# Places in the groups by a running count instead of sixteen matrix products

## The chip, the cores and the metric

The kernel runs on one core of one Trainium2 chip. The metric is the device time of the whole program in microseconds, lower is better. Engines are TensorE (PE), VectorE (DVE), ScalarE (ACT), GpSimd (POOL) and SyncE (SP, which here only issues DMAs); each works through its own queue in order, and they wait for each other by semaphores.

## The reference

Inputs: x (128 graphs of 128 nodes, 128 features), adj (128 x 128 x 128), weights of a graph layer and of eight experts.

```python
def gnn(x):      h = layer_norm(x) * gamma + beta
                 return x + relu((adj @ h) @ W_rel + b_rel + h @ W_root)
def ffn(x):      idx = top_k(x @ Wg + bg, 2)           # two of eight experts for each token, weight 1 each
                 y_e = gelu(x @ W1[e] + b1[e]) @ W2[e] + b2[e]
                 return sum of y_e over the two chosen experts
x = x + gnn(layernorm(x))
x = x + ffn(layernorm(x))
```

## The kernel before

The work has two stages. The graph stage takes the 128 graphs in 32 units of 4 (`UB`). For each unit it transposes adj and the normalised x, makes the products of the layer, adds, takes the second layer norm's statistics and the gates of 8 experts. A token's two experts make one of 28 groups (`NG`). A token is then scattered by GpSimd (one indirect DMA of 128 rows for each graph, L480) to a row of a DRAM table that is sorted by group; rows wait for that in 8 buffers (`ROWS_DEEP`, units). The chunk stage walks over that table in 92 chunks of 128 or 256 rows, each of one group, so that a chunk needs the weights of two experts alone, and scatters the results to their places in the output (L489).

The change sits where a token's row number is worked out, once for each pair of units (8 graphs, `PB`), 16 times in all. On VectorE `top2` finds the two experts in 12 small steps and gives a `code`. `mark` (L839) compares the code with the 28 codes: `onehot`, 8 x 28 values in bf16 for each partition. TensorE adds into a PSUM tile `ps_r` (8 x 28 for each partition), which holds from the start, by an f32 product (L1277), the first row number of each group, and is never cleared. `ranks` (L1206, L1209) adds eight products: with a strict triangle for the tokens ahead in the same graph, with ones for those of the graphs ahead. `ranks_of_own` (L844) multiplies `ps_r` with `onehot` and `positions` (L849) sums over the groups: a row number for each token. Then `counts` (L1216, L1218) adds eight more products, after which each of the eight slices holds the base plus all tokens so far; the next pair starts from there. Semaphore `s_cnt` tells that this is done: `mark` of the next pair waits for it, and so do the tables of chunks: `early_table` (L787) after 11 pairs and `late_table` (L869) after all 16.

The order of the work is written out by hand, for each engine. TensorE's loop at n = 1 to 32 issues, in this order: root(n-2), back(n-3), transposes of z(n-1), conv(n-2), `ranks` for even n from 6, `counts` for odd n from 7, transposes of adj(n), products(n-1). VectorE runs `slot(n)` for n = 0 to 33: copies of products(n-2) (L664, L665), statistics of unit n (L672), sums and statistics of unit n-3 (L695, L703), between them the steps of `top2` (begun in odd n, ended in even n); in even n from 6 `mark` stands after the sums and `ranks_of_own` with `positions` at the end; `means2` (L710) copies four means to the row, near the end of each slot. ScalarE normalises, copies transposes out of PSUM and takes square roots; its last step for a unit is `stds2` (L511). So 13 pairs (0 to 12) go through the loop in full; pair 13 is marked and ranked in slot 32, and pairs 14 and 15 come after the loop, among the first chunks of the next stage (`prepare`, `low_part` and `finish` on VectorE, `up` and `down` on TensorE). SyncE loads x and adj four units ahead; the chunk rows come from the sorted table once their scatters have landed.

Of the kernel before, what the change touches and what calls it, by code (L numbers as in the profile page):

```python
# [20 lines left out]
BF16 = mybir.dt.bfloat16  # L21
# [6 lines left out]
P = 128  # L28
# [43 lines left out]
T_VALS = T_BASE + NG  # L72
# [19 lines left out]
def constants():  # L92
# [6 lines left out]
    t[:, T_BASE:T_BASE + NG] = [g * REGION + C for g in range(NG)]  # L99
    t[:, T_VALS + NG:T_VALS + 2 * NG] = [a for a, b in PAIRS]  # L100
# [34 lines left out]
def build(nc, x, adj, W_rel, b_rel, W_root, gamma, beta, Wg, bg, W1, b1, W2, b2, table, ids, pad, out):  # L135
    rows_dram = nc.dram_tensor("rows_by_group", [NG * REGION, ROW], F32, kind="Internal").ap()

    with ExitStack() as ctx:  # L138
# [15 lines left out]
        tri_rest = sb("tri_rest", [P, P], BF16)  # L154
        ones = sb("ones", [P, P], BF16)
        ones_f = sb("ones_f", [P, P])
        ones_row = sb("ones_row", [1, P])
        eps1 = sb("eps1", [P, 1])
        eps2 = sb("eps2", [P, 1])
        base_row = sb("base_row", [1, 2 * UB, NG])  # L160
# [50 lines left out]
        onehot = sb("onehot", [P, PB, NG], BF16)  # L211
# [13 lines left out]
        late_base = sb("late_base", [P, NG])  # L225
        early_cols = sb("early_cols", [P, 4], I32)
# [58 lines left out]
        ps_r = bank7[:, 0, 0:PB * NG].rearrange("p (b g) -> p b g", b=PB)  # L285
        ps_wg, ps_cb, ps_cr = bank4[:, 0, 0:E], bank4[:, 0, P:2 * P], bank4[:, 0, 2 * P:2 * P + 1]
# [48 lines left out]
        s_cnt = sem("counts_in_psum")  # L335
# [115 lines left out]
        def _(pool):  # L451
            pool.memset(ones[:, :], 1.0).then_inc(s_ready, 1)
            pool.memset(ones_row[:, :], 1.0).then_inc(s_ready, 1)
# [40 lines left out]
        def _(act):  # L494
# [14 lines left out]
            def stds2(n):  # L509
                act.wait_ge(s_bn2, n + 1)  # L510
                act.activation(std2[:, n % 2], st2[:, n % 2, :, 2], ACT.Sqrt, bias=eps1[:, 0:1], scale=1.0 / P)\  # L511
                    .then_inc(s_std2, 1)
# [115 lines left out]
        def _(dve):  # L628
            def setup():
                dve.wait_ge(s_tab, 16)  # L630
                dve.tensor_copy(base_row[:, :, :], tab[0:1, None, T_BASE:T_BASE + NG].to_broadcast([1, PB, NG]))\
# [4 lines left out]
                dve.tensor_scalar(tri_rest[:, :], tab[:, T_TRI:T_TRI + P], -1.0, 1.0, ALU.mult, ALU.add)\  # L636
                    .then_inc(s_setup, 1)
# [69 lines left out]

            def means2(n):
                dve.wait_ge(s_bn2, n + 1)
                dve.tensor_copy(row[:, n % ROWS_DEEP, :, E + MEAN], st2[:, n % 2, :, 1])  # L710
# [71 lines left out]
            def early_table():  # L782
# [3 lines left out]
                dve.wait_ge(s_cnt, EARLY_PAIRS)  # L786
                dve.tensor_tensor(cnt_e[:, :], ps_r[:, 0], wide_base, ALU.subtract).then_inc(s_te, 1)  # L787
# [39 lines left out]
                    .then_inc(s_te, 1)  # L827
                yield
# [5 lines left out]
            def mark(pair):  # L834

                dve.wait_ge(s_top, TOP_STEPS * pair + TOP_STEPS)
                if pair > 0:
                    dve.wait_ge(s_cnt, pair)
# [193 lines left out]
            def slot(n, early=iter(())):  # L1032
# [43 lines left out]
                if 3 <= n:  # L1076
                    means2(n - 3)
# [270 lines left out]
```

## Time and profile before

| | us |
|---|---|
| median of 3 runs (514.82 to 515.26) | 515.08 |
| the profiled execution, its own time | 513.63 |
| its span in the profile | 511.5 |

| engine | busy us | share of the span | instructions |
|---|---|---|---|
| TensorE products | 455.9 | 89% | 3750 |
| VectorE | 373.3 | 73% | 1545 |
| ScalarE | 357.6 | 70% | 975 |
| GpSimd | 299.3 | 59% | 303 |

The graph stage fills the first 175 us or so, the chunk stage the time from about 180 us on; between them the first chunks and the last pairs are mixed. Busy shares are means over both stages, so a stretch has to be looked at by itself. Times in rows are in us from the span's start unless marked ns; a row gives engine, line, operation, what is written from what is read, and in brackets the idle time ahead of it and what ended that.

### The profile page before, as it was taken

Reading aid. Unit: us, or ns where it says so; the run is one execution under the profiler, and the core shown is the slowest. Engines: PE = TensorE matmul, PEld = TensorE weight load, DVE = VectorE, ACT = ScalarE, POOL = GpSimd, SP = SyncE. Lnnn points to the kernel's source line nnn. Section 1 sums busy time; section 2 is a strip of 40 time slices with the busy share of each in tenths; the row PEclk is TensorE's granted clock in tenths of the full one; section 3 lists DMA queues with packets and bytes.
Section 4 is the critical chain, followed back from the end, with each engine's and each line's share of the span. In section 5 each row is a group of like instructions: output and inputs, shape, how many; then the busy total and the mean of one; then the engine's idle time right before and its main releaser. Section 6 shows DMA issues by size and latency. Waiting matters only on the chain. (4 is left out here: it accounts for less than half of the span.)

```text
span 511.5 us, 12840 instructions
## 1 busy us (share of the span) xinstructions
PE 455.9 (89%) x3750; PEld 424.9 (83%) x3750; DVE 373.3 (73%) x1545; ACT 357.6 (70%) x975; POOL 299.3 (59%) x303
## 2 busy tenths in 40 slices
PE   4999999999999867589999999999999999999994
PEld 3878888888888666589998898898898898898894
DVE  3699999999999777776666666666666666666661
ACT  3777788788876626267677677677777777777763
POOL 0736777777776754776554554554554555455454
PEclk9999999999999979799999999999999999999998
DMA  8945576765553121222212222222121222122110
GB/s 232 293 117 182 182 218 203 217 196 164 151 161 96 62 64 54 72 83 75 75 62 64 61 66 63 69 70 59 57 74 63 62 67 69 50 64 70 49 39 9
DMA packets 66899, 52.20 MB, mean 102 GB/s; under 512 B 10680, under 2 KB 62530, under 8 KB 66832
## 3 DMA queue, kind: packets, MB, share of 16 engines
q1 hardware_dynamic: 56736, 34.19, 23.8%
q0 software_dynamic: 9088, 17.07, 9.3%
q8 instruction: 31, 0.51, 0.5%
q14 instruction: 36, 0.29, 0.2%
q10 hardware_dynamic: 1008, 0.14, 0.2%
HBM read 30.53 MB, written 22.66 MB: 104 GB/s over the span
## 5 line engine op out<-in xcount | busy, mean ns | idle before, releaser
L489 POOL DMA_INDIRECT out_rows<-ob,out_ids x156 | 157.6, 1010 | 133.1 <-DVE ob L1028 88.1
L582 ACT ACTIVATE gT<-bank,wbuf 128x256 f32<-128x256 f32 (+1 forms) x368 | 132.5, 443 | 76.6 <-PE bank L1254 36.3
L480 POOL DMA_INDIRECT rows_by_group<-row,pos x128 | 126.2, 986 | 60.0 <-issue 39.8
L1268 PE MATMUL bank<-wbuf,gT 128*128 128x128 f32 x1248 | 154.5, 275 | 0.4 <-ACT gT L582 0.4
L1268 PEld LDWEIGHTS bank<-wbuf,gT 128*128 128x128 f32 x1248 | 147.2, 192 | 0.6 <-ACT gT L582 0.6
L1254 PE MATMUL bank<-xsT,w1buf 128*128 128x256 f32 x768 | 107.6, 289 | 9.6 <-DVE xsT L1019 6.9
L1254 PEld LDWEIGHTS bank<-xsT,w1buf 128*128 128x128 f32 x768 | 96.1, 191 | 12.4 <-issue 12.2
L1028 DVE TENSOR_TENSOR ob<-bank,xb 128x256 f32<-128x256 f32 (+1 forms) x92 | 34.9, 380 | 67.0 <-PE bank L1268 66.9
L519 ACT ACTIVATE gz<-xin,bias,rstd 128x128 f32<-128x128 f32 x128 | 52.4, 481 | 0.2 <-DVE bias L685 0.2
L1231 PE MATMUL bank<-tab,xs 128*128 128x128 f32 x156 | 33.9, 285 | 17.6 <-DVE xs L982 8.7
L982 DVE TENSOR_SCALAR xs<-rows 128x128 f32<-128x128 f32 x156 | 49.1, 349 | 0.0
L972 DVE CAST w1buf<-w_hl 128x512 fp32r x64 | 29.2, 456 | 27.2 <-issue 27.1
L997 DVE SCALAR_TENSOR_TENSOR xb<-rows,b_pair 128x128 f32<-128x128 f32 x156 | 48.2, 341 | 0.0
L1198 PEld LDWEIGHTS bank<-w_back,cT 128*128 128x128 f32 x256 | 35.2, 195 | 14.4 <-issue 14.4
L564 ACT ACTIVATE wbuf<-experts 128x258 f32 (+1 forms) x92 | 45.6, 496 | 0.0
L563 ACT ACTIVATE w1buf<-w_hl 128x512 fp32r x64 | 41.2, 644 | 1.3 <-issue 1.3
L695 DVE SCALAR_TENSOR_TENSOR row<-gz,kappa,bank 128x136 f32<-128x136 f32 x128 | 38.9, 347 | 3.0 <-PE bank L1198 3.0
L973 DVE COPY wbuf<-experts 128x258 f32 (+1 forms) x92 | 32.1, 349 | 11.8 <-issue 11.8
L1231 PEld LDWEIGHTS bank<-tab,xs 128*128 128x128 f32 x156 | 19.3, 143 | 22.8 <-DVE xs L982 13.3
L572 ACT ACTIVATE xsT<-bank 128x256 fp32r<-128x256 f32 x64 | 25.1, 392 | 18.1 <-PE bank L1231 18.1
L1188 PE MATMUL bank<-aT,pr 128*128 128x128 f32 x256 | 34.9, 280 | 2.7 <-DVE pr L665 2.7
L1173 PE MATMUL bank<-w_prod,zT 128*128 128x136 f32 x256 | 36.3, 286 | 0.1
(145 smaller groups left out, 677.9 us busy)
## 6 DMA issues: line engine op xcount, KB each, us to landing
rows<-rows_by_group SPq DMA_DIRECT2D x64, 132.0 KB
xin<-in_x SPq DMA_DIRECT2D x32, 256.0 KB, 3.7
ain<-in_adj SPq DMA_DIRECT2D x32, 256.0 KB, 4.0
rows_by_group<-pad_rows SPq DMA_DIRECT2D x14, 264.0 KB
out_rows<-ob,out_ids POOLq DMA_INDIRECT x156, 2.3
rows_by_group<-row,pos POOLq DMA_INDIRECT x128, 2.6
rows<-rows_by_group SPq DMA_DIRECT2D x28, 66.0 KB
experts<-in_L_ffn_W SPq DMA_DIRECT2D x1, 1024.0 KB, 6.1
```

The lines of the kernel that those rows point to most:

```text
L480: pool.indirect_dma_start(rows_dram, bass.IndirectOffsetOnAxis(ap=pos[:, pair % 4, g:g + 1], axis=0), row[:, r, b, E:E + ROW], None).then_ ...
L489: pool.indirect_dma_start(out, bass.IndirectOffsetOnAxis(ap=out_ids[:, c % (2 * BUFS), j:j + 1], axis=0), ob[:, m, j], None, bounds_check= ...
L519: last = act.activation(gz[:, n % 4, b, E:GW], xin[:, n % LOADS, b], ACT.Identity, bias=bias[:, n % 4, b:b + 1], scale=rstd1[:, n % 4, 1, ...
L563: act.activation(w1buf[:, m, 1], w1_hl[:, bass.ds(e, 1)].rearrange("p o w c -> p (o w) c"), ACT.Copy)
L564: act.activation(wbuf[:, m, 1, skip:PACK], experts[:, bass.ds(e, 1), skip:PACK].rearrange("p o c -> p (o c)"), ACT.Copy)\
L582: last = act.activation(gT[:, t, s, h, 0:size], ps_h[t][s][:, h, 0:size], ACT.Gelu, bias=wbuf[:, m, s, PACK - HT + h:PACK - HT + h + 1])
L695: last = dve.scalar_tensor_tensor(row[:, n % ROWS_DEEP, b, 0:GW], gz[:, n % 4, b], kappa[:, n % 4, b:b + 1], ps_x[:, b // 2, b % 2], ALU.m ...
L982: last = dve.tensor_scalar(xs[:, t, j], rows[:, m, j, 0:P], rows[:, m, j, MEAN:MEAN + 1], rows[:, m, j, RSTD:RSTD + 1], ALU.subtract, ALU. ...
L997: last = dve.scalar_tensor_tensor(xb[:, m, j], rows[:, m, j, 0:P], rows[:, m, j, MID:MID + 1], b2_pair[:, bass.ds(g, 1)].rearrange("p o c ...
L1231: last = pe.transpose(ps_xs[xs_bank(c)][:, j * P:(j + 1) * P], xs[:, c % 2, j], ident)
L1254: last = pe.matmul(ps_h[t][s][:, h], w1buf[:, m, s, w, h * P:(h + 1) * P], xsT[:, t, v], start=w + v == 0, stop=w == 1)
L1268: last = pe.matmul(ps_y[t][:, j], gT[:, t, s, h, j * P:(j + 1) * P], wbuf[:, m, s, HID + h * P:HID + (h + 1) * P], start=s + h == 0, stop= ...
```

## The change

The carried sums move from PSUM to SBUF. `hot` holds the marks in the order group, graph, with one more column ahead of the eight graphs of each group: the number of this partition's tokens that the group has so far. `onehot` becomes a view of it (a step of 9 bf16 values, 18 bytes, between neighbouring groups). VectorE scans `hot` into `upto` (28 x 9 = 252 elements, `go_on` sets the sum to zero at each group's start), and copies the last column back to `hot` after the pair's `rank_m`. TensorE then makes three bf16 products, of 224 columns each: the triangle on `onehot`, ones on the bases (split into two bf16 parts in two partitions), ones on the first eight columns of `upto`; `ps_r` is begun anew for each pair. The counts that the two tables need come from a fourth small product (28 columns) after pair 10 and after pair 15. `ranks` of pairs 0 to 12 moves to the odd n that follows, `ranks_of_own` and `positions` too. `counts` and `s_cnt` are gone, and so is the product of the bases at the start. The second means are copied by ScalarE ahead of the square root.

```diff
@@ -97,6 +98,9 @@
     t[:, T_BASE:T_BASE + NG] = [g * REGION + C for g in range(NG)]
+    whole = t[0, T_BASE:T_BASE + NG].astype(np.int64)
+    t[0, T_PART:T_PART + NG] = whole // 2048 * 2048
+    t[1, T_PART:T_PART + NG] = whole % 2048
     t[:, T_VALS + NG:T_VALS + 2 * NG] = [a for a, b in PAIRS]
@@ -151,13 +155,12 @@
         tri = sb("tri", [P, P], BF16)
-        tri_rest = sb("tri_rest", [P, P], BF16)
         ones = sb("ones", [P, P], BF16)
         ones_f = sb("ones_f", [P, P])
-        ones_row = sb("ones_row", [1, P])
         eps1 = sb("eps1", [P, 1])
         eps2 = sb("eps2", [P, 1])
-        base_row = sb("base_row", [1, 2 * UB, NG])
+        base_parts = sb("base_parts", [P, 2 * UB, NG], BF16)
+        go_on = sb("go_on", [P, NG, 2 * UB + 1], BF16)
         w_in = sb("w_in", [P, 2, P])
@@ -208,7 +211,9 @@
         code = sb("code", [P, PB])
-        onehot = sb("onehot", [P, PB, NG], BF16)
+        hot = sb("hot", [P, NG, PB + 1], BF16)
+        upto = sb("upto", [P, NG, PB + 1], BF16)
+        onehot = hot[:, :, 1:].rearrange("p g b -> p b g")
         rank_m = sb("rank_m", [P, PB, NG])
@@ -283,6 +289,7 @@
         ps_r = bank7[:, 0, 0:PB * NG].rearrange("p (b g) -> p b g", b=PB)
+        ps_cnt = bank7[:, 0, 512 - NG:512]
         ps_wg, ps_cb, ps_cr = bank4[:, 0, 0:E], bank4[:, 0, P:2 * P], bank4[:, 0, 2 * P:2 * P + 1]
@@ -450,7 +456,7 @@
             pool.memset(ones[:, :], 1.0).then_inc(s_ready, 1)
-            pool.memset(ones_row[:, :], 1.0).then_inc(s_ready, 1)
+            pool.memset(hot[:, :, 0], 0.0).then_inc(s_ready, 1)
             pool.memset(eps1[:, :], EPS).then_inc(s_ready, 1)
@@ -508,6 +514,7 @@
                 act.wait_ge(s_bn2, n + 1)
+                act.activation(row[:, n % ROWS_DEEP, :, E + MEAN], st2[:, n % 2, :, 1], ACT.Copy)
                 act.activation(std2[:, n % 2], st2[:, n % 2, :, 2], ACT.Sqrt, bias=eps1[:, 0:1], scale=1.0 / P)\
@@ -628,13 +635,13 @@
                 dve.wait_ge(s_tab, 16)
-                dve.tensor_copy(base_row[:, :, :], tab[0:1, None, T_BASE:T_BASE + NG].to_broadcast([1, PB, NG]))\
+                dve.tensor_copy(base_parts[:, :, :], tab[:, None, T_PART:T_PART + NG].to_broadcast([P, PB, NG]))\
                     .then_inc(s_setup, 1)
                 dve.tensor_copy(tri[:, :], tab[:, T_TRI:T_TRI + P]).then_inc(s_setup, 1)
-                dve.tensor_scalar(tri_rest[:, :], tab[:, T_TRI:T_TRI + P], -1.0, 1.0, ALU.mult, ALU.add)\
-                    .then_inc(s_setup, 1)
+                dve.memset(go_on[:, :, 0], 0.0)
+                dve.memset(go_on[:, :, 1:], 1.0).then_inc(s_setup, 1)
@@ -705,10 +712,6 @@
-            def means2(n):
-                dve.wait_ge(s_bn2, n + 1)
-                dve.tensor_copy(row[:, n % ROWS_DEEP, :, E + MEAN], st2[:, n % 2, :, 1])
-
             def rstds2(n):
@@ -783,8 +786,8 @@
-                dve.wait_ge(s_cnt, EARLY_PAIRS)
-                dve.tensor_tensor(cnt_e[:, :], ps_r[:, 0], wide_base, ALU.subtract).then_inc(s_te, 1)
+                dve.wait_ge(s_rank, EARLY_PAIRS)
+                dve.tensor_copy(cnt_e[:, :], ps_cnt).then_inc(s_te, 1)
                 yield
@@ -825,6 +828,7 @@
                     .then_inc(s_te, 1)
+                dve.tensor_scalar(taken_rows[:, :], taken[:, :], float(C), None, ALU.mult)
                 yield
@@ -834,14 +838,25 @@
                 dve.wait_ge(s_top, TOP_STEPS * pair + TOP_STEPS)
+                dve.tensor_tensor(onehot, tab[:, None, T_CODE:T_CODE + NG].to_broadcast([P, PB, NG]),
+                                  code[:, :, None].to_broadcast([P, PB, NG]), ALU.is_equal).then_inc(s_hot, 1)
+
+            def counted_on(pair):
+
+                if pair == 0:
+                    dve.wait_ge(s_ready, 6)
                 if pair > 0:
-                    dve.wait_ge(s_cnt, pair)
-                dve.tensor_tensor(onehot[:, :, :], tab[:, None, T_CODE:T_CODE + NG].to_broadcast([P, PB, NG]),
-                                  code[:, :, None].to_broadcast([P, PB, NG]), ALU.is_equal).then_inc(s_hot, 1)
+                    dve.wait_ge(s_rank, pair)
+                dve.wait_ge(s_hot, 2 * pair + 1)
+                dve.tensor_tensor_scan(upto[:, :, :].rearrange("p g b -> p (g b)"), go_on[:, :, :].rearrange("p g b -> p (g b)"),
+                                       hot[:, :, :].rearrange("p g b -> p (g b)"), 0.0, ALU.mult, ALU.add)\
+                    .then_inc(s_hot, 1)
                 dve.wait_ge(s_rank, pair + 1)
-                dve.tensor_tensor(rank_m[:, :, :], ps_r, onehot[:, :, :], ALU.mult).then_inc(s_rread, 1)
+                dve.tensor_tensor(rank_m[:, :, :], ps_r, onehot, ALU.mult).then_inc(s_rread, 1)
+                dve.wait_ge(s_hot, 2 * pair + 2)
+                dve.tensor_copy(hot[:, :, 0], upto[:, :, PB])
@@ -865,8 +880,8 @@
-                dve.wait_ge(s_cnt, PAIR_UNITS)
-                step(dve.tensor_tensor(cnt[:, :], ps_r[:, 0], late_base[:, :], ALU.subtract))
+                dve.wait_ge(s_rank, PAIR_UNITS)
+                step(dve.tensor_tensor(cnt[:, :], ps_cnt, taken_rows[:, :], ALU.subtract))
                 yield
@@ -1066,6 +1081,8 @@
                 some(1)
+                if placing:
+                    counted_on(pair)
                 for b in range(0, UB, 2):
@@ -1073,13 +1090,11 @@
                 some(1)
-                if 3 <= n:
-                    means2(n - 3)
                 some(1)
-                if placing:
-                    ranks_of_own(pair)
+                if n % 2 == 1 and 7 <= n < UNITS or n == UNITS:
+                    ranks_of_own((n - 6) // 2)
                     next(early, None)
-                    positions(pair)
+                    positions((n - 6) // 2)
                 if n == 0:
@@ -1107,8 +1122,8 @@
             mark(last_pair - 1)
+            counted_on(last_pair - 1)
             low_part(1)
-            means2(UNITS - 1)
             rstds2(UNITS - 1)
@@ -1119,6 +1134,7 @@
             mark(last_pair)
+            counted_on(last_pair)
             low_part(2)
@@ -1200,24 +1216,20 @@
-                pe.wait_ge(s_hot, pair + 1)
-                if pair == EARLY_PAIRS:
-                    pe.wait_ge(s_te, 1)
-                last = pe.matmul(ps_r, tri[:, :], onehot[:, :, :], start=False, stop=False, skip_group_check=True)
-                for b in range(PB - 1):
-                    m = PB - 1 - b
-                    last = pe.matmul(ps_r[:, b + 1:PB], ones[:, :], onehot[:, b:b + 1].to_broadcast([P, m, NG]),
-                                     start=False, stop=False, skip_group_check=True)
+                if pair > 0:
+                    pe.wait_ge(s_rread, pair)
+                pe.wait_ge(s_hot, 2 * pair + 1)
+                pe.matmul(ps_r, tri[:, :], onehot, start=True, stop=False, skip_group_check=True)
+                pe.matmul(ps_r, ones[:, :], base_parts[:, :, :], start=False, stop=False, skip_group_check=True)
+                pe.wait_ge(s_hot, 2 * pair + 2)
+                last = pe.matmul(ps_r, ones[:, :], upto[:, :, 0:PB].rearrange("p g b -> p b g"), start=False, stop=True,
+                                 skip_group_check=True)
+                if pair in (EARLY_PAIRS - 1, PAIR_UNITS - 1):
+
+                    if pair >= EARLY_PAIRS:
+                        pe.wait_ge(s_te, 1)
+                    last = pe.matmul(ps_cnt, ones[:, :], upto[:, :, PB], start=True, stop=True, skip_group_check=True)
                 last.then_inc(s_rank, 1)
-
-            def counts(pair):
-
-                pe.wait_ge(s_rread, pair + 1)
-                pe.matmul(ps_r, tri_rest[:, :], onehot[:, :, :], start=False, stop=False, skip_group_check=True)
-                for b in range(1, PB):
-                    last = pe.matmul(ps_r[:, 0:b], ones[:, :], onehot[:, b:b + 1].to_broadcast([P, b, NG]),
-                                     start=False, stop=False, skip_group_check=True)
-                last.then_inc(s_cnt, 1)
@@ -1274,7 +1286,6 @@
             pe.wait_ge(s_setup, 6)
-            pe.matmul(ps_r, ones_row[:, :], base_row[:, :, :], start=True, stop=False, skip_group_check=True)
             pe.wait_ge(s_wg, 16)
@@ -1288,10 +1299,10 @@
                     conv(n - 2)
-                if n % 2 == 0 and n >= 6:
-                    ranks((n - 6) // 2)
                 if n % 2 == 1 and n >= 7:
-                    counts((n - 7) // 2)
+                    ranks((n - 7) // 2)
+                if n == UNITS:
+                    ranks(PAIR_UNITS - 3)
                 if n < UNITS:
@@ -1299,20 +1310,17 @@
             conv(UNITS - 1)
-            counts(PAIR_UNITS - 3)
             chunk_transpose(1)
             up(1)
-            counts(PAIR_UNITS - 2)
             chunk_transpose(2)
             down(1)
-            counts(PAIR_UNITS - 1)
             for c in range(4, CHUNKS + 2):
                     if c == DROPS + 1:
```

## Rows read from the trace of the kernel before

**Rows 1.** Busy us (and instructions) of PE, PEld, DVE, ACT, POOL in one pair.

```profile
90.00:100.42 10.42, 10.09 (x85) 8.93 (x84) 9.89 (x47) 8.37 (x24) 7.91 (x8) 1.00 0.68 207
```

**Rows 2.** Timeline, VectorE, one pair of slots: start, us, engine, line, operation.

```profile
97.35 0.19 DVE L664 COPY gz<-bank 128x32 f32<-128x32 f32 x1
...
100.32 0.39 DVE L839 TENSOR_TENSOR onehot<-tab,code 128x224 bf16<-128x224 f32 x1
...
100.62 0.20 DVE L679 RECIPROCAL rstd<-std 128x8 f32<-128x8 f32 x1
...
101.49 0.17 DVE L710 COPY row<-st 128x4 f32<-128x4 f32 x1
...
101.56 0.39 DVE L844 TENSOR_TENSOR rank_m<-bank,onehot 128x224 f32<-128x224 f32 x1
...
101.99 0.39 DVE L849 TENSOR_REDUCE pos<-rank_m 128x8 uint32<-128x224 f32 x1
...
102.83 0.19 DVE L664 COPY gz<-bank 128x32 f32<-128x32 f32 x1 [0.46 <-PE bank L1173]
...
107.60 0.35 DVE L710 COPY row<-st 128x4 f32<-128x4 f32 x1
...
107.77 0.19 DVE L664 COPY gz<-bank 128x32 f32<-128x32 f32 x1
```

**Rows 3.** Timeline, TensorE, the same pair.

```profile
100.76 0.27 PE L1206 MATMUL bank<-onehot,tri 128*128 128x224 bf16 x1 [0.34 <-DVE onehot L839]
...
102.63 1.02 PE L1181 MATMUL bank<-zT,w_root 128*128 128x512 f32 x2
...
105.75 0.26 PE L1216 MATMUL bank<-onehot,tri_rest 128*128 128x224 bf16 x1
...
106.21 0.60 PE L1154 MATMUL bank<-tab,ain 128*128 128x128 f32 x4
...
107.57 1.02 PE L1181 MATMUL bank<-zT,w_root 128*128 128x512 f32 x2
```

**Rows 4.** Groups by line and shape: busy us, mean ns of one, idle before.

```profile
L531 ACT ACTIVATE row<-st 128x4 f32<-128x4 f32 x32 | 6.4, 198 | 0.0
...
L817 DVE TENSOR_TENSOR tab<-e_at,tab 128x28 f32<-128x28 f32 x1 | 0.2, 176 | 0.0
...
L839 DVE TENSOR_TENSOR onehot<-tab,code 128x224 bf16<-128x224 f32 x16 | 6.1, 384 | 0.1
...
L885 DVE TENSOR_TENSOR_SCAN c_end<-halves,zero_g 128x28 f32<-128x28 f32 x2 | 0.3, 203 | 0.0
...
L672 DVE BATCH_NORM_STATS2 st<-xin 128x6 f32<-128x256 f32 x64 | 26.7, 423 | 4.3 <-DMA xin<-in_x 4.3
```

**Rows 5.** Timeline, GpSimd, one of a pair's eight scatters.

```profile
46.15 0.97 POOL L480 DMA_INDIRECT rows_by_group<-row,pos  x1 [0.30 <-issue]
```

**Rows 6.** Line 958's instructions: ns least, median, most; first and last start.

```profile
L958 DVE TENSOR_TENSOR drop<-tab,bank x2: 152/175/198, 232.3 to 232.4; 128x24 f32<-128x24 f32 x1, 128x4 f32<-128x4 f32 x1
```

**Rows 7.** Timeline, where the graph stage ends.

```profile
173.26 0.62 DVE L695 SCALAR_TENSOR_TENSOR row<-gz,kappa,bank 128x136 f32<-128x136 f32 x2 [0.80 <-PE bank L1198]
...
186.09 0.69 ACT L550 ACTIVATE cT<-bank,const_root 128x512 f32<-128x512 f32 x1 [4.21 <-PE bank L1188]
...
187.12 2.02 PE L1198 MATMUL bank<-w_back,cT 128*128 128x136 f32 x8
...
193.43 0.39 DVE L844 TENSOR_TENSOR rank_m<-bank,onehot 128x224 f32<-128x224 f32 x1 [0.22 <-PE bank L1209]
...
200.00 1.65 PE L1254 MATMUL bank<-xsT,w1buf 128*128 128x256 f32 x12 [1.48 <-DVE xsT L1019]
...
204.66 0.19 DVE L869 TENSOR_TENSOR cnt<-bank,late_base 128x28 f32<-128x28 f32 x1 [1.37 <-PE bank L1218]
```

**Rows 8.** Timeline, the start.

```profile
8.39 1.08 PE L1277 MATMUL bank<-base_row,ones_row 1*128 1x224 f32 x2 [0.49 <-DVE bet_mat L641]
...
23.93 1.79 DVE L710 COPY row<-st 128x4 f32<-128x4 f32 x1
```

More of the change, by code:

```diff
@@ L71 @@
 T_BASE = T_CODE + NG
-T_VALS = T_BASE + NG
+T_PART = T_BASE + NG
+T_VALS = T_PART + NG
 T_EARLY = T_VALS + 5 * NG
@@ L225, in build @@
         late_base = sb("late_base", [P, NG])
+        taken_rows = sb("taken_rows", [P, NG])
         early_cols = sb("early_cols", [P, 4], I32)
@@ L334, in build @@
         s_rread = sem("ranks_read")
-        s_cnt = sem("counts_in_psum")
         s_pos = sem("positions_ready")
```

## The prediction

> **What bounds the kernel now.** I read the busy times by stretch first, then the timeline of one pair of units, then the wait list's largest entries inside the same stretch. In one pair of the graph stage, 10.42 us long, TensorE is busy 10.09 us, VectorE 9.89, ScalarE 8.37 [rows 1]. Two engines near their limit: the timeline has to say which of them waits. VectorE's slot n begins with L664. The two slots between the three L664 rows last 5.48 (even n) and 4.94 us [rows 2]. In the even slot VectorE ends its work with `pos` (L849, 101.99) and stands idle for 0.46 us until TensorE's products come; in the same slot TensorE stood idle 0.34 us for `onehot` [rows 2, 3]. So the even slot is a ring: VectorE up to `mark`, TensorE's eight rank products, transposes, products, VectorE again. The odd slot has no such wait on TensorE: from root product to root product it is full, 102.63 to 107.57, of which the eight count products take 0.46 (105.75 to 106.21) [rows 3]. The pair's 10.42 us are thus set by TensorE in the odd slot and by the ring in the even one; VectorE is just beside them.
>
> **TensorE's side of the change.** The rank and count products go, 0.46 us in each slot; three products of 224 columns come, in the odd slot only. By count, 3/8 of 0.46 is 0.17 us; at 0.46 nothing would be saved; I take 0.28, as the three have more columns than the mean of the eight. TensorE then needs 4.48 + 4.76 = 9.24 us for a pair. `mark` and the scan run in the even slot and TensorE uses them in the next, so the ring is cut too. Two of the three products read their moving operand in steps of 18 bytes; no row shows that. It costs between nothing and what f32 operands cost: the root product of 512 f32 columns stands in 1.02 us [rows 3], so 0.45 for 224 columns, 0.7 more for the two. With that TensorE is at 9.9 us, below VectorE as worked out next, so it adds nothing to the sum. If TensorE were the bound, a pair would be 0.5 to 1.2 us shorter.
>
> **VectorE's side** now decides, and its sum must be made by starts, as consecutive instructions overlap: after the 0.39 us `onehot` the next one starts 0.30 later [rows 2], so an instruction occupies its duration less 0.09.
> - Free time now. After L849 (0.39 long) the next could start at 102.29; it starts at 102.83: 0.54 free [rows 2].
> - Means to ScalarE: L710 holds VectorE from 101.49 to 101.56 in the even slot, 107.60 to 107.77 in the odd: 0.24 a pair less. ScalarE gets two copies like L531, 0.2 us each [rows 4], with 2.05 us of 10.42 idle [rows 1]. They stand before the square root and the next unit's normalisation, 0.2 us later; z's transposes are not the bound once TensorE has over a microsecond to spare. Without that slack it would be 0.4 a pair.
> - The scan of 252 elements. No row has this size. The elementwise rows give 146 ns plus 1.06 ns an element (L817 with 28: 176; L839 with 224: 384). The scan of 28 has 203 [rows 4]. If its surplus is all fixed, 252 elements take 0.44; if it is per element (57/28 = 2.04 ns), 0.66. I take 0.66, because each sum needs the one before it, which is a reason for time at each element: 0.57 by starts.
> - The copy of 28 carries stands between `rank_m` and `pos`, where 0.13 us is lost now to their dependence (101.56 to 101.99 against 0.30): from 0 to 0.17 (a stalled L710); I take 0.05.
> - `rank_m` and `pos` move from the even slot to the odd one, no cost; they wait for products that TensorE finished in the middle of the slot. `pos` comes one slot later to GpSimd, which issues eight scatters of 1.27 us for a pair, 10.2 us [rows 5]: its rate is no bound at these periods, and eight row buffers give it the slot.
> - The stride. `mark` now writes, and `rank_m` reads, 224 values of two bytes in steps of 18 bytes. Nothing to pay is one end: L672 reads 256 elements, each 512 bytes from the last, in 423 ns, where 146 + 256 x 1.06 gives 417 [rows 4]. The other end is L958, the only row that also writes in small steps (24 bytes): 24 elements in 198 ns, 26 more than 146 + 24 x 1.06, so 1.1 ns an element [rows 6], or 0.25 us for 224. It steps in destination and source at once, so the surplus is 0.25 for the two instructions together if one kind alone pays, 0.50 if each does. It is the nearer row (small steps, a write); I take the middle, 0.38 a pair.
>
> The Trainium skill has a rule on this, in Vector Engine (DVE) Microarchitecture Reference, section 5.2: a port keeps its full rate only on runs of two adjacent words, and hops at every element were measured there at 1.7 to 2.5 ns a column. By it the two instructions would pay 0.30 to 0.65 us a pair together, and no stride would be free; L672's 423 ns shows a hop at every element without a loss, L958's 198 one with it.
>
> Sum for a pair: 10.42 - 0.54 - 0.24 + 0.57 + 0.05 + 0.38 = 10.64, 0.22 longer than now. Without the stride it is 10.26, 0.16 shorter. Thirteen pairs go through the loop this way: +2.9 us.
>
> **Outside the thirteen pairs.**
> - The early chunk table's steps lose the 0.54 free once: +0.5.
> - Pair 13 (slot 32): VectorE waits 0.80 us there for TensorE [rows 7], which will by then be ahead: -0.80 - 0.07 + 0.57 + 0.05 + 0.38 = +0.1.
> - Before the last unit's `back`, the count products stood between conv and a transpose: ScalarE had cT at 186.78, `back` began at 187.12 [rows 7]: -0.25.
> - Pair 14: `mark`, scan, then the low part on which TensorE waits, then `rank_m`, which waited 0.22 for TensorE [rows 7]: 0.57 + 0.04 (its wait for `mark`) + 0.38 - 0.22 - 0.07 = +0.7.
> - Pair 15: TensorE waits 1.48 us for the low part that stands behind the scan [rows 7], so all of 0.57 + 0.04 + 0.38 = 0.99 counts. But L869 no longer waits 1.37 us for counts behind `down(1)` [rows 7]: together -0.4. Next on VectorE is then the register load for chunk 4.
> - Start: the base product at L1277 (1.08 us on TensorE) goes, and with it up to 0.6 before the first transposes of z; two memsets on VectorE give back 0.2 to 0.3. An L710 of 1.79 us, held up while GpSimd computes, goes too [rows 8]; the conv behind it is mostly held by other things. From 0 to 2.2 together; I take -0.8.
>
> Sum: 2.9 + 0.5 + 0.1 - 0.25 + 0.7 - 0.4 - 0.8 = +2.8 us (2.75). The chunk stage behind it is unchanged and keeps the shift. Against the profiled execution's 513.63 us (span 511.5 and 2.1 around it) that is 516.4; that execution lies 1.45 under the median of the runs, 515.08, so for a median I say 517.9.
>
> **Rivals.**
> 1. Strided access is free, as at L672: 16 pairs x 0.38 = 6.1 us less, -3.3: 511.8, faster. For it: L672. Against it: L958. This decides the sign: the change is slower from about 0.2 us a pair of stride cost on.
> 2. Each strided instruction pays by its slope. The two L958 rows, 4 and 24 elements, differ by 46 ns for 20 elements, 2.3 ns an element, against 1.06: 0.28 each, 0.56 a pair, 16 x 0.18 = 2.9 more: 520.8. For it: the slope needs no guess of the fixed part. Against: only two rows, and the stepped source there lies in PSUM. This is the mechanism of the Trainium skill's Vector Engine (DVE) Microarchitecture Reference, section 5.2; its upper figure would give 0.65 and an estimate of 522.2.
> 3. The scan runs at one element a cycle: 0.22 x 16 = 3.5 less: 514.4. For it: 203 against 176 could be a fixed surplus of a scan. Against: a running sum is a chain, and 2.04 is close to twice 1.06.
> 4. TensorE stays the bound, since the strided moving operand costs it more than the 1.4 us a pair it has to spare against 10.64: then each of the two would have to take 0.8 us, nearly twice the f32 price. I give it no chance of its own; its times would be those above rival 2.
>
> **Numbers.** Forecast 517.9: 0.48, its own range 515.6 to 519.8 (stride 0.25 to 0.50). Strided free: 0.29. By the slope: 0.14. Scan at full rate: 0.09. Under 510 lie only the fast end of rival 1 (start worth its 2.2) and a fast scan together with it; above 522 what the two instructions would pay beyond 0.64 a pair. Range 510 to 522. A measurement of this kernel can tell 0.2%, 1.03 us, from no change. Faster: nine tenths of rival 1, half of rival 3, a little of the forecast's own lower end: 0.36. Within: 0.13. Slower: 0.51.
>
> **What would show it.** In the timeline of one pair: no idle time ahead of L664 in either slot, idle time of about a microsecond on TensorE instead; the scan at 0.66 us; `onehot` and `rank_m` at 0.5 to 0.65 us instead of 0.38; the pair at 10.6. If `onehot` and `rank_m` stay at 0.38, rival 1 holds. If VectorE still waits at L664, the ring was not what set the even slot, and the whole sum is wrong.

## The result: 17 us slower, three and a half per cent

The changed kernel takes 532.18 us (median of four runs, 531.86 to 533.83). The kernel before took 514.95 us on the same chip. The ratio is 1.0341, with a 95% interval of 1.0319 to 1.0363. The prediction named the direction, but its 517.9 lies 14 us too low and the upper end of its range, 522, 10 us too low. The profiled execution took 532.25 us against 513.63, with a span of 530.3 against 511.5.

The groups by shape come first: busy us, mean ns of one, idle time before it. This is the kernel after; L841 is `mark`, L851 the scan, L857 `rank_m`, L859 the copy of the carries, L517 ScalarE's copy of the means, L1222 and L1223 two of the three products.

```profile
L841 DVE TENSOR_TENSOR hot<-tab,code 128x224 bf16<-128x224 f32 x16 | 18.4, 1148 | 0.1
...
L851 DVE TENSOR_TENSOR_SCAN upto<-go_on,hot 128x252 bf16<-128x252 bf16 x16 | 10.9, 684 | 1.6
...
L1222 PE MATMUL bank<-hot,tri 128*128 128x224 bf16 x16 | 9.1, 569 | 4.5 <-DVE hot L841 4.5
...
L857 DVE TENSOR_TENSOR rank_m<-bank,hot 128x224 f32<-128x224 f32 x16 | 8.9, 559 | 2.9 <-PE bank L1231 2.6 <-PE bank L1225 0.3
...
L517 ACT ACTIVATE row<-st 128x4 f32<-128x4 f32 x32 | 6.6, 207 | 21.5 <-DVE st L710 21.5
...
L1223 PE MATMUL bank<-base_parts,ones 128*128 128x224 bf16 x16 | 4.6, 289 | 0.0
...
L859 DVE COPY hot<-upto 128x28 bf16<-128x28 bf16 x16 | 3.7, 232 | 0.0
```

One line is far off. `mark` does the same 224 comparisons as in [rows 4], where it took 384 ns; now it takes 1148, because each two-byte result goes 18 bytes from the last. `rank_m`, which reads in that step, went from 0.39 us [rows 2] to 559 ns. The scan has 684 ns, where 0.66 was forecast, and ScalarE's copy 207, where 0.2 was.

The windows show what this does to a pair: stretch, its length, then busy us (and instructions) of PE, PEld, DVE, ACT and POOL, granted clock, DMA share, GB/s. This is the kernel after; the second stretch is the end of the graph stage.

```profile
96.53:107.97 11.44, 10.10 (x73) 8.40 (x72) 11.22 (x48) 8.67 (x27) 7.95 (x9) 1.00 0.61 194
200.00:222.00 22.00, 16.32 (x79) 13.78 (x79) 16.40 (x58) 8.37 (x24) 11.22 (x12) 0.68 0.16 52
```

A pair lasts 11.44 us, where it lasted 10.42 [rows 1], and VectorE works in 11.22 of them. TensorE has twelve instructions fewer and 1.3 us to spare. So VectorE sets the pair, as was forecast, but the pair is 0.8 us longer than the forecast 10.64. The timeline of one pair in the kernel after (start, us, engine, line, operation, the wait before it in brackets) shows where:

```profile
96.53 0.18 DVE L671 COPY gz<-bank 128x32 f32<-128x32 f32 x1
...
98.50 0.66 PE L1178 MATMUL bank<-tab,gz 128*128 128x128 f32 x4 [1.34 <-ACT gz L526]
...
99.88 0.57 PE L1222 MATMUL bank<-hot,tri 128*128 128x224 bf16 x1
...
100.27 0.28 PE L1223 MATMUL bank<-base_parts,ones 128*128 128x224 bf16 x1
...
100.38 0.57 PE L1225 MATMUL bank<-upto,ones 128*128 128x224 bf16 x1
...
100.77 0.62 PE L1170 MATMUL bank<-tab,ain 128*128 128x128 f32 x4
...
101.23 1.09 PE L1189 MATMUL bank<-w_prod,zT 128*128 128x136 f32 x8
...
101.88 0.39 DVE L864 TENSOR_REDUCE pos<-rank_m 128x8 uint32<-128x224 f32 x1
...
102.36 0.19 DVE L671 COPY gz<-bank 128x32 f32<-128x32 f32 x1
...
105.34 1.15 DVE L841 TENSOR_TENSOR hot<-tab,code 128x224 bf16<-128x224 f32 x1
...
106.59 0.68 DVE L851 TENSOR_TENSOR_SCAN upto<-go_on,hot 128x252 bf16<-128x252 bf16 x1
...
107.97 0.18 DVE L671 COPY gz<-bank 128x32 f32<-128x32 f32 x1
```

L671 (L664 before) opens a slot. No bracket stands at it in either slot, as forecast, where 0.46 us stood in [rows 2]. The prediction's sum with the two measured strides in place of its 0.38 gives 10.64 - 0.38 + 0.76 + 0.18 = 11.20 us. Of the 0.24 left, some 0.07 is the scan, which starts 1.25 us after the start of `mark` and so only when that has ended. The other 0.17 is at the end of the odd slot: `pos` is over at 102.27, the next instruction of VectorE could have started 0.09 earlier than that, and it starts at 102.36, just after TensorE's products L1189 end at 102.32. The two stepped products each hold TensorE 0.39 us by starts (99.88 to 100.27, 100.38 to 100.77); the unstepped one holds it 0.11. They stand just ahead of those products, behind transposes that had waited 1.34 us for ScalarE's `gz`.

Along the whole run, after against before: the start came 1.15 us earlier, 13 pairs took 13.3 more, early steps and rest of the loop 0.65, pair 13 another 1.8, conv to `back` 0.3 less, pair 14 1.5, pair 15 2.3, the chunk stage 0.6. Together +18.7, against 18.8 between the spans. The rows of the kernel after that show the end of the graph stage, again in the timeline:

```profile
36.64 1.16 DVE L841 TENSOR_TENSOR hot<-tab,code 128x224 bf16<-128x224 f32 x1
...
186.06 0.62 DVE L702 SCALAR_TENSOR_TENSOR row<-gz,kappa,bank 128x136 f32<-128x136 f32 x2 [0.80 <-PE bank L1214]
...
198.54 2.05 PE L1204 MATMUL bank<-aT,pr 128*128 128x128 f32 x8 [2.55 <-DVE pr L672]
...
209.32 0.57 DVE L857 TENSOR_TENSOR rank_m<-bank,hot 128x224 f32<-128x224 f32 x1 [0.26 <-PE bank L1225]
...
217.69 2.90 PE L1266 MATMUL bank<-xsT,w1buf 128*128 128x256 f32 x12 [2.21 <-DVE xsT L1034]
...
221.66 0.57 DVE L857 TENSOR_TENSOR rank_m<-bank,hot 128x224 f32<-128x224 f32 x1 [2.63 <-PE bank L1231]
...
222.89 0.18 DVE L884 TENSOR_TENSOR cnt<-bank,taken_rows 128x28 f32<-128x28 f32 x1
```

### The profile page after: what moved, and what is told of

Same layout as the page of the kernel before. It is cut to its first block and busy times, and to the rows that moved or that the text cites. A ratio compares the mean times of both kernels' runs of the same rounds, so it can differ in the third digit from the quotient of the medians.

```text
span 530.3 us, 12473 instructions
## 1 busy us (share of the span) xinstructions
PE 458.7 (86%) x3542; PEld 418.4 (79%) x3542; DVE 395.1 (75%) x1547; ACT 362.3 (68%) x1007; POOL 299.2 (56%) x303
## 5 line engine op out<-in xcount | busy, mean ns | idle before, releaser
L1266 PE MATMUL bank<-xsT,w1buf 128*128 128x256 f32 x768 | 109.9, 293 | 10.1 <-DVE xsT L1034 6.9
L1266 PEld LDWEIGHTS bank<-xsT,w1buf 128*128 128x128 f32 x768 | 98.4, 196 | 13.2 <-issue 13.0
L1214 PEld LDWEIGHTS bank<-w_back,cT 128*128 128x128 f32 x256 | 35.1, 195 | 15.1 <-issue 14.3
L1178 PE MATMUL bank<-tab,gz 128*128 128x128 f32 x128 | 20.8, 286 | 20.3 <-ACT gz L526 20.1
```

The source lines that it names most:

```text
L1266: last = pe.matmul(ps_h[t][s][:, h], w1buf[:, m, s, w, h * P:(h + 1) * P], xsT[:, t, v], start=w + v == 0, stop=w == 1)
```

## The experiments

Two theories stood against each other for the 14 us. The first: the two-byte stepped write of `mark` costs 0.76 us a pair and carries nearly all of it, since VectorE is the bound. The rivals: the stepped products hold TensorE and through it the pair, or the order of the work (ranks one slot later, more on VectorE) costs this much, stride or no stride.

**The write alone.** The comparison walks the same buffer in the order in which it lies, so that it writes runs of eight values; everything else stays.

```diff
-                dve.tensor_tensor(onehot, tab[:, None, T_CODE:T_CODE + NG].to_broadcast([P, PB, NG]),
-                                  code[:, :, None].to_broadcast([P, PB, NG]), ALU.is_equal).then_inc(s_hot, 1)
+                dve.tensor_tensor(hot[:, :, 1:], tab[:, T_CODE:T_CODE + NG, None].to_broadcast([P, NG, PB]),
+                                  code[:, None, :].to_broadcast([P, NG, PB]), ALU.is_equal).then_inc(s_hot, 1)
```

> The changed kernel, with one thing altered: the comparison that makes the marks goes through its 224 elements in the order in which they lie in memory (group, then graph: runs of 8 bf16 values) instead of in steps of 18 bytes. Theory: the slow mark (1.15 us where it was 0.38) is the price of writing two-byte values in steps, and VectorE sets the pair. Then the mark falls to 0.38 to 0.45 us, a pair from 11.44 to about 10.7 us, and the time to 518 to 521 us. Rival A: the mark is slow for where it now stands (TensorE reading the same tile, GpSimd's scatters); then it stays above 0.9 us and the time at 530 or more. Rival B: the later place of the ranks is what costs; then the mark falls but the time stays above 527.

Measured: 518.48 us (517.77 to 519.94), 1.0094 of the kernel before [1.006, 1.0128]. One changed loop order gives 13.7 us back. A pair falls to 10.70 us. The group of `mark` in this kernel is back at its old time:

```profile
L841 DVE TENSOR_TENSOR hot<-tab,code 128x224 bf16<-128x224 f32 x16 | 6.1, 384 | 0.1
```

The first theory holds, and both rivals fall as the cause of the 14 us.

**How much of it in the loop.** The same edit for pairs 0 to 12 only (`if pair <= 12:` ahead of it); the last three pairs keep the stepped write.

> The changed kernel with the marks written in the order of memory for pairs 0 to 12 alone; the last three pairs keep the steps of 18 bytes. It splits what the run called e1_mark_order gained (13.7 us) into loop and end. Theory: 13 pairs give 13 x 0.74 = 9.6 us, so 522.5 us (521 to 524); the last three cost 1.2 to 1.5 us each, more than their 0.76, since they stand on the path and the idle time keeps TensorE at the lower clock for longer. Rival: they cost just their 0.76: 520.8 or less.

Measured: 522.14 us (520.27 to 524.15), 1.0152 [1.0125, 1.0178]. Of the 13.7 us, 10.0 came from the thirteen pairs, 0.77 each, which is the 0.764 that `mark` lost: a microsecond on VectorE is a microsecond of the pair. The traces agree: from the first `mark` to that of pair 13 the kernel after takes 151.1 us (36.64 to 187.77) and this one 141.1 (36.28 to 177.37).

What the last three pairs cost stays open. By medians they gave 3.7, 1.2 each, inside the theory. By the ratios, which set each run against the kernel before on its own chip, it is 3.0, and by the two profiled executions (518.67 and 520.27 us) 1.6, 0.5 each. The four runs of this kernel spread over 3.9 us, so a cost of just 0.76 each, 2.3 together, is not excluded. The granted clock, which differs there from one execution to the next (below), adds to that.

**Every step out.** The write as above, and now ranks, products and `rank_m` run in memory order too; only the last sum reads f32 values in a step of 32 bytes.

```diff
-        ps_r = bank7[:, 0, 0:PB * NG].rearrange("p (b g) -> p b g", b=PB)
+        ps_r = bank7[:, 0, 0:PB * NG].rearrange("p (g b) -> p g b", b=PB)
 ...
-                pe.matmul(ps_r, tri[:, :], onehot, start=True, stop=False, skip_group_check=True)
+                pe.matmul(ps_r, tri[:, :], hot[:, :, 1:], start=True, stop=False, skip_group_check=True)
 ...
-                    dve.tensor_reduce(pos[:, pair % 4], rank_m[:, :, :], AX.X, ALU.add).then_inc(s_pos, 1)
+                    dve.tensor_reduce(pos[:, pair % 4], rank_m[:, :, :].rearrange("p g b -> p b g"), AX.X, ALU.add).then_inc(s_pos, 1)
 ...
```

> As the run before, and everything else that touched the marks in steps goes in the order of memory too: the three products read runs of 8 or 9 and leave their places in the order group, graph; the multiplication that reads the marks reads runs of 8; the sum over groups that follows reads f32 values 32 bytes apart in its place. Theory: TensorE's two stepped products fall from 0.57 to about 0.28 us, which is worth nothing while VectorE sets the pair; the multiplication falls from 0.56 to about 0.4; the sum rises from 0.386 by at most as much. Time 516 to 520 us, within 2 us of the run before. Rival: TensorE's stepped reads are on the path; then it is 4 us or more faster than the run before.

Measured: 516.06 us, 1.0044 [1.002, 1.0069]; 2.4 us under the first experiment, a little more than its theory allowed. The groups by shape of this kernel:

```profile
L864 DVE TENSOR_REDUCE pos<-rank_m 128x8 uint32<-128x224 f32 x16 | 9.0, 560 | 0.0
...
L857 DVE TENSOR_TENSOR rank_m<-bank,hot 128x224 f32<-128x224 f32 x16 | 6.1, 381 | 0.8 <-PE bank L1231 0.8
...
L1222 PE MATMUL bank<-hot,tri 128*128 128x224 bf16 x16 | 4.4, 276 | 3.1 <-DVE hot L841 3.1
```

VectorE gains nothing: what `rank_m` gets back (559 to 381), the sum pays (386 to 560). The gain is TensorE's: 569 to 276 ns a product. The pair went from 10.70 to 10.54 us, so those products were partly on the path, with 0.16 us a pair, close to the 0.17 read at the end of the odd slot above. With every step out, VectorE is busy in nearly all of a pair, by this kernel's windows (columns as above):

```profile
96.77:107.31 10.54, 9.50 (x72) 8.33 (x71) 10.51 (x47) 8.45 (x27) 8.10 (x9) 1.00 0.64 201
```

That is still slower than before. The scan (0.57 by starts), the copy (0.05) and the stepped sum (0.18) cost VectorE 0.80 us a pair, and the free time (0.54) and the means (0.24) gave back 0.78. By these terms the pair would be 10.44 us. The 0.1 us above that is at the scan, in the timeline of this kernel:

```profile
99.79 0.38 DVE L841 TENSOR_TENSOR hot<-tab,code 128x224 bf16<-128x224 f32 x1
100.09 0.19 DVE L686 RECIPROCAL rstd<-std 128x8 f32<-128x8 f32 x1
100.27 0.68 DVE L851 TENSOR_TENSOR_SCAN upto<-go_on,hot 128x252 bf16<-128x252 bf16 x1
100.87 0.74 DVE L710 BATCH_NORM_STATS2 st<-row 128x6 f32<-128x256 f32 x2
```

The scan starts 0.10 after the end of `mark` and 0.48 after its start, where in the kernel before the same statistics stood 0.41 after (100.32 [rows 2] to 100.73, below): 0.07 is lost in waiting for `mark`. By starts the scan then takes 0.60, not 0.57. So the sum that the prediction gave for a pair without a stride, 10.26, was 0.1 too low as well. The row of the kernel before:

```profile
100.73 0.71 DVE L703 BATCH_NORM_STATS2 st<-row 128x6 f32<-128x256 f32 x2
```

**The scan's price.** Each scan is made twice, the first into a buffer that nobody reads; otherwise the kernel is the last one.

> The run called e2_all_order with each scan made twice (the first into a tile that nobody reads). Theory: VectorE sets the pair there, so the pair goes from 10.54 to 11.13 us by starts (0.6) and the time up by 16 x 0.6 = 9.6 us to 525 to 527; read the other way, the scan is what keeps the version without steps from being faster than the kernel before. Rival: TensorE, GpSimd or ScalarE sets the pair there; then less than 5 us is added.

Measured: 525.74 us (524.07 to 526.48), 9.7 us over the last kernel. Sixteen scans cost 0.6 us each in time, about their duration by starts, and in the traces a pair goes from 10.55 us on average to 11.12. That they cost all of it confirms VectorE as the bound.

**The price of a step, by itself.** Appended behind the kernel before, so that its whole time isn't to be compared: the same comparison into seven layouts, a multiplication that reads in three, one scan, and products that read in five. The comparisons run in this order: contiguous, and values of two bytes at 18, 20, 16 and 4 bytes (L1162 to L1166), values of four bytes at 36 and contiguous (L1167, L1168), two-byte values in runs of eight (L1170). L1173, L1175 and L1178 read contiguous, two bytes at 18 and four bytes at 36. The products L1364 to L1367 read two-byte columns contiguous and at 18, 4 and 16 bytes.

> The kernel before, and behind the last work of VectorE and TensorE some instructions that change no result: the comparison of 224 elements with its result written in different ways (bf16 contiguous; bf16 in steps of 18, 20, 16 and 4 bytes; f32 in steps of 36 bytes and contiguous; bf16 in runs of 8), the multiplication with a second operand read contiguous, as bf16 in steps of 18 bytes, as f32 in steps of 36 bytes, a scan of 252, and products with ones whose 224 moving bf16 columns lie contiguous, in steps of 18, 4 and 16 bytes and in runs of 8. Theory: a two-byte write that isn't next to the one before costs 4.5 ns an element in itself, so all four bf16 steps show 1.0 to 1.2 us and f32 in steps no more than 0.65; contiguous and runs of 8 show 0.38. Stepped reads show 0.56 for both types. Stepped moving columns show 0.5 to 0.6 on TensorE against 0.27. Rival: the price belongs to the step, not the width: then f32 at 36 bytes is as slow as bf16 at 18. Rival: it belongs to the place in the kernel: then none of them is over 0.6 here.

The timeline of that stretch:

```profile
507.01 0.39 DVE L1162 TENSOR_TENSOR q_flat<-tab,code 128x224 bf16<-128x224 f32 x1
507.31 1.13 DVE L1163 TENSOR_TENSOR q_row<-tab,code 128x224 bf16<-128x224 f32 x1
508.06 1.38 DVE L1164 TENSOR_TENSOR q_bf<-tab,code 128x224 bf16<-128x224 f32 x1
...
510.03 0.64 DVE L1166 TENSOR_TENSOR q_b<-tab,code 128x224 bf16<-128x224 f32 x1
510.56 0.55 DVE L1167 TENSOR_TENSOR q_f<-tab,code 128x224 f32<-128x224 f32 x1
...
511.36 0.39 DVE L1170 TENSOR_TENSOR q_row<-tab,code 128x224 bf16<-128x224 f32 x1
...
511.79 0.39 DVE L1173 TENSOR_TENSOR q_f<-rank_m,q_flat 128x224 f32<-128x224 f32 x1
...
512.22 0.57 DVE L1175 TENSOR_TENSOR q_f<-rank_m,q_row 128x224 f32<-128x224 f32 x1
...
512.82 0.56 DVE L1178 TENSOR_TENSOR q_f<-rank_m,q_f 128x224 f32<-128x224 f32 x1
...
514.15 0.37 PE L1364 MATMUL bank<-q_flat,ones 128*128 128x224 bf16 x1 [8.30 <-DVE q_row L1181]
514.31 0.59 PE L1365 MATMUL bank<-q_row,ones 128*128 128x224 bf16 x1
514.73 0.36 PE L1366 MATMUL bank<-q_b,ones 128*128 128x224 bf16 x1
514.89 0.58 PE L1367 MATMUL bank<-q_b,ones 128*128 128x224 bf16 x1
```

For a read the width doesn't matter: 0.57 and 0.56 against 0.39. For a write it seems to: 0.55 for four bytes at a step of 36, 1.13 to 1.38 for two bytes at 18 and 20. No two rows have both widths at one step; the nearest are L958, 2.2 ns a value with four bytes at 24, its source stepped too ((198 - 146) / 24, [rows 6]), and 5.5 here with two at 20. The theory's one price of 4.5 ns for every two-byte step did not hold: 18 bytes cost that, 16 and 20 cost 5.5 and 4 bytes 2.2. Nor is the buffer's layout the fault: the same buffer, written in runs of eight, costs nothing more (L1170). And since `mark`'s 1.13 us show here too, the place in the kernel is not the cause.

TensorE pays for its steps of 18 and 16 bytes (L1365, L1367) and not for 4 (L1366, against L1364). These products ran at a granted clock of 0.50, the lower level; at full clock the step of 4 was not run.

**Which parts of the change were worth something.** Three runs start from the kernel before. The means by ScalarE alone:

```diff
+                act.activation(row[:, n % ROWS_DEEP, :, E + MEAN], st2[:, n % 2, :, 1], ACT.Copy)
-                if 3 <= n:
-                    means2(n - 3)
```

> The kernel before with one part of the change alone: the second means are copied by ScalarE ahead of the square root, not by VectorE. Theory: in the loop TensorE sets the odd slot and the ring the even one, so of VectorE's 0.24 us a pair little comes back (0.07 in the even slot, 13 times: 0.9 us); at the start the copies that were held up for 1.8 and 0.7 us while GpSimd computes are gone, 0.5 to 2 us. Time 512 to 514 us. Rival: the copies were covered; then 515 as before.

Measured: 513.34 us, 0.9982 [0.9965, 0.9999], in the theory's range but not for its reasons. The pair stays at 10.43 us, since the time freed on VectorE is only spent waiting at the next slot for TensorE (0.53 us, where [rows 2] had 0.46), as the ring in the prediction has it. Nor did the start lose its stall: the timeline of this kernel has it at another instruction, and the loop begins only 0.07 us earlier (VectorE's copy at 40.24, before at 40.31). Where the 0.9 us come from, no row shows.

```profile
21.54 2.49 DVE L686 SCALAR_TENSOR_TENSOR bias<-st,rstd 128x4 f32<-128x4 f32 x1
...
102.89 0.19 DVE L665 COPY gz<-bank 128x32 f32<-128x32 f32 x1 [0.53 <-PE bank L1171]
```

Next, on top of that, the order of the change with the arithmetic of before: ranks are read one slot later, the counts follow in the even slot, the sixteen products and the contiguous `mark` stay.

```diff
-                if placing:
-                    ranks_of_own(pair)
+                if n % 2 == 1 and 7 <= n < UNITS or n == UNITS:
+                    ranks_of_own((n - 6) // 2)
 ...
-                if n % 2 == 0 and n >= 6:
-                    ranks((n - 6) // 2)
+                if n % 2 == 0 and n >= 8:
+                    counts((n - 8) // 2)
                 if n % 2 == 1 and n >= 7:
-                    counts((n - 7) // 2)
+                    ranks((n - 7) // 2)
+                if n == UNITS:
+                    ranks(PAIR_UNITS - 3)
```

> The run before (means by ScalarE), and the eight rank products go one slot later, as in the change, with their counts in the even slot after; the sixteen products and the marks in their old order stay, no scan. So it has the change's order without its cheaper TensorE and without its dearer VectorE. Theory: the ring of the even slot is cut; TensorE then needs 4.94 us in each slot, 9.9 for a pair instead of 10.42, VectorE 9.6: 13 times 0.5 is 6.8 us, and 1 to 2 at the start: 505 to 509 us. Rival: the later place of the ranks is itself what costs in the changed kernel (places come later, rows are held longer, ScalarE's normalisation is waited for); then 514 us or more.

Measured: 511.2 us, 0.9941 [0.9924, 0.9959], a pair of about 10.27 us. Faster than before, as this theory had it and its rival not, but 2 us short of its 505 to 509. The timeline names what I had left out: `mark` may not overwrite its buffer until the counts have read it, and those now come later.

```profile
98.78 0.39 DVE L840 TENSOR_TENSOR onehot<-tab,code 128x224 bf16<-128x224 f32 x1 [0.43 <-PE bank L1216]
```

So the last run gives `onehot` a second buffer and lets `mark` wait for the counts of one pair earlier.

```diff
-        onehot = sb("onehot", [P, PB, NG], BF16)
+        onehot2 = sb("onehot2", [P, 2, PB, NG], BF16)
 ...
-                if pair > 0:
-                    dve.wait_ge(s_cnt, pair)
+                if pair > 1:
+                    dve.wait_ge(s_cnt, pair - 1)
 ...
```

> Sixteen products, ranks one slot later, means by ScalarE (the run called e5_sixteen_later), and the marks in two buffers in turn, so that a pair's marks no longer wait for the counts of the pair ahead (0.43 us in each even slot of that run). Theory: TensorE alone sets the pair then, 4.94 us in each slot: 10.27 falls to 9.9 to 10.0 us, 13 times 0.3 is 4 us: 506 to 508.5 us. Rival: GpSimd, eight scatters of 1.28 us for a pair, is next: the pair stays at 10.2 and the time at 510 to 511.

Measured: 508.47 us (508.13 to 509.67), 0.9881 [0.986, 0.9902]. That is 6.5 us faster than the kernel before and 24 faster than the change. One pair by this kernel's windows:

```profile
97.89:108.01 10.12, 10.12 (x85) 8.97 (x84) 9.69 (x45) 8.77 (x28) 7.81 (x8) 1.00 0.65 206
```

TensorE is busy in the whole of it, VectorE in 9.69 us. This pair is one of the longer; nine in a row, from VectorE's copy at 57.87 to that at 148.01, take 10.02 us on average, a little over the theory's 9.9 to 10.0. The ring is cut and TensorE is the bound, its sixteen products included. GpSimd, the rival in this run, does not set the pair, but it has nothing to spare: its eight scatters take 10.2 us without a longer pause, so they start 0.96 us behind the places of pair 0 (43.25 to 44.21) and 2.95 behind those of pair 10 (143.58 to 146.53).

## Why the prediction missed

**What held.** The ring: the later ranks cut the wait ahead of L664, VectorE became the bound and TensorE got 1.3 us to spare; the experiment with only the later order is faster for the same reason. The scan (0.684 us for the forecast 0.66), ScalarE's copies (0.207 for 0.2), the earlier start (1.15 us for 0.8), the early steps (0.65 for 0.5) and conv to `back` (0.29 for 0.25).

**The step that failed is the stride.** It was put at 0 to 0.50 us a pair for `mark` and `rank_m` together, and taken as 0.38. They measured 0.764 and 0.175, together 0.94. The second was sized well; the first was four times its half. The upper end came from L958 [rows 6], which was called the nearer row because it writes in small steps. But its values are four bytes wide and those of `mark` two, and the probe points to that: 1.78 ns a value at a step of 36 bytes with four bytes ((546 - 146) / 224 from its group), 4.4 with two at 18. None of the rows read before wrote narrow values in steps; the bound should have been called open above, not closed at 0.50.

The Trainium skill's rule (Vector Engine (DVE) Microarchitecture Reference, section 5.2), 1.7 to 2.5 ns a column for hops at every element, agrees with the probe's 1.78 for four bytes. The two-byte writes at 16 to 20 bytes took 4.4 to 5.5 ns here, above that band, and for them the measurement decides. The rival built on the slope, 0.56 a pair, fell with it: right mechanism, and again the wide value's price. (Its two rows also differ in step: by the code of L958, the one of 24 elements writes at 24 bytes, the one of 4 at 8.)

The miss follows. In profiled times it is 532.25 - 516.4 = 15.9 us (14.3 in medians, as the 1.45 us added for the median was not found again). The stride's 0.94 - 0.38 = 0.56 us for each of sixteen pairs is 9.0 of it. The rest, 6.9, are smaller steps:

- *TensorE adds nothing to the sum.* It has time to spare in a pair but not where its stepped products stand. They cost 0.16 us a pair (2.4 us in time, by the run with every step out). With the 0.07 at which the scan waits for `mark`, that makes the rest of the loop's miss, 13 x 0.24 = 3.1 us.
- *Pair 13, the 0.80 us wait goes.* It stayed, to the hundredth: 186.06 [0.80], as in [rows 7]. I had argued that TensorE would be ahead by then. It had spare time, but it spent it waiting for ScalarE's `gz`, here 1.75 us up to 180.41, and was full from there on; an engine that waits for the others in every pair isn't ahead. Beyond the stride, 1.1 us.
- *Pair 14*, 1.5 us for the forecast 0.7, which is its 0.56 of stride and 0.2 more.
- *Pair 15, -0.4.* It was +2.3, 2.1 beyond the stride. The wait of L869 (now L884) for the counts did go, as forecast. But `rank_m` ahead of it now waits 2.63 us for TensorE, which came late and worked slowly: the twelve products of `up(2)` took 1.65 us [rows 7] and take 2.90 (217.69).

That last goes with the granted clock. The same 22 us of the kernel before, by its windows (columns as above):

```profile
190.00:212.00 22.00, 12.05 (x108) 11.17 (x108) 16.94 (x76) 9.79 (x24) 11.91 (x13) 0.89 0.17 53
```

There TensorE was granted 0.89 of full speed on average; in the kernel after, 10 us later, 0.68, so more of the stretch ran at the lower of its two levels, 1.2 instead of 2.4 GHz. Before that it had idled, 2.55 us for `pr` (198.54) for one. The run with the marks in order for pairs 0 to 12 has the same code for pair 15, its slow `mark` included, and happened to have the higher clock there: 1.00 during `up(2)`, where the kernel after had 0.50. Its timeline:

```profile
207.19 1.65 PE L1270 MATMUL bank<-xsT,w1buf 128*128 128x256 f32 x12 [1.24 <-DVE xsT L1038]
209.85 0.57 DVE L861 TENSOR_TENSOR rank_m<-bank,hot 128x224 f32<-128x224 f32 x1 [1.31 <-PE bank L1235]
211.08 0.18 DVE L888 TENSOR_TENSOR cnt<-bank,taken_rows 128x28 f32<-128x28 f32 x1
```

`up(2)` is back at 1.65 us and `rank_m` waits 1.31 instead of 2.63. From `rank_m` of pair 14 to the counts this kernel takes 12.29 us, the kernel after 13.57, the kernel before 11.23. So 1.3 of pair 15's 2.3 us go with the clock, by one execution of each; the other 1.0 come without it, 0.9 more than the forecast with its stride put right, and their cause stays open.

The chunk stage, which was to keep the shift, added 0.6; the start gave 0.35 more than forecast.

**What the start's stall was.** The prediction took L710's 1.79 us away with the instruction [rows 8]. The start did gain what was forecast, but not from this: the run with the means alone shows 2.49 us at L686 instead, the kernel after 1.98 at the same instruction (its L692), and with the means alone the loop began only 0.07 us earlier. The stall moved to another small instruction. That the 1.15 us came from the base product and the memsets is then the likelier, but no run shows it.

## What to carry to other kernels

When a change turns a layout, look in the trace for a row with the same width of value, the same step and the same side, read or write; if there is none, leave the bound open upward. Let the loop of the writing instruction run in the order in which the buffer lies, and put a step that can't be avoided where it is cheapest: here on VectorE's read (0.18 us) and not on a two-byte write (0.76). When two engines are close to their limit, moving a read one slot later and giving the buffer a second copy (508.5 us here) can be worth more than less arithmetic on the one engine, paid for on the other.

## What the runs showed of the hardware

- A stepped two-byte write on VectorE took 1.13 us for 224 values at 18 bytes, 1.38 at 16 and 20, 0.64 at 4, and 0.39 in runs of eight. Four-byte values at 36 took 0.55. Stepped reads of either width took 0.56 to 0.57, contiguous ones 0.39.
- TensorE's moving operand of 224 two-byte columns took 0.59 and 0.58 us at steps of 18 and 16 bytes, 0.36 at 4 and 0.37 contiguous in the probe, at a granted clock of 0.50; in the loop, at 1.00, it took 0.57 at 18 and 0.28 contiguous. So the stepped product took the same at either clock. The Trainium skill, SBUF — State Buffer, Specifications (TRN2), has lines of 16 bytes that need two hits each for the full rate; steps of 16 and more slow and of 4 free is what that rule would give.
- A scan of 252 two-byte values took 0.684 us and one of 28 four-byte values 0.203 [rows 4]; if the width plays no part, that is (684 - 203) / 224 = 2.15 ns a value, about twice the 1.06 of the elementwise rows.
